# A decoder layer on one core: one projection part, a few context steps and the early loads and sums in another order

## The diff under test

On PE, in the pairs that are not the last of a batch, one part of the projection of v goes ahead of the eighth scores and one from ahead of the next pair's first scores to behind its second; in the tail the second half of the first output projection goes ahead of the fourth context group. VectorE takes the rests of the context in another order in the tail. On ScalarE the raw tiles of q and k weights are loaded for the pair after the next behind the second block of a pair, where they were loaded for the third next at its end; the sums of squares of raw tiles go behind other blocks, and those of w_out and the v weights leave the seventh and eighth blocks. No operation is added or taken away.

```diff
--- before.py
+++ after.py
@@ -41,15 +41,15 @@
 
 PE_BODY = """
     S2 P000+ P001+ P002+ S3 P003+ P010+ M1- S4 P011+ P012+ P013+ P100+ S5 P101+ P102+ P103+ P110+ M0 S6 WC++
-    P111+ P112+ P113+ S7 P200+ P201+ P202+ P203+ P210+ P211+ S0+ S1+ P212+ P213+
+    P111+ P112+ P113+ P200+ S7 P201+ P202+ P203+ P210+ S0+ S1+ P211+ P212+ P213+
 """
 DVE_BODY = """
     L70- L71- CL21 R0 X1 L00 L01 X2 R1 WL2+ L10 R2 X3 CL00+ L11 R3 OL1- X4 L20 L21 L30 L31 R4 CL01+
     X5 L40 L41 R5 CL10+ X6 OL0 WC++ L50 L51 R6 CL11+ X7 WL0++ L60 L61 R7 CL20+ X0+ WL1++
 """
 ACT_BODY = """
-    E00 E01 CH21 E10 E11 WN0++ E20 E21 WI2++ CH00+ WN1++ E30 E31 OH1- E40 E41 CH01+ E50 E51 CH10+ WN2++ OH0 E60 E61
-    CH11+ E70 E71 CH20+ WI0+++ WI1+++
+    E00 E01 CH21 E10 E11 WI0++ WI1++ E20 E21 WI2++ CH00+ E30 E31 OH1- WN0++ E40 E41 CH01+ WN1++ E50 E51 CH10+ WN2++ OH0
+    E60 E61 CH11+ E70 E71 CH20+
 """
 POOL_BODY = """
     WH2+ H00 H01 H10 H11 H20 H21 H30 H31 H40 H41 H50 H51 WH0++ H60 H61 WH1++ H70 H71
@@ -59,14 +59,14 @@
 """
 
 PE_TAIL = """
-    S2 S3 M1- S4 G0 S5 G1 M0 S6 G2 B00 S7 G3 B01 B10 B11 M1 B20 N0 B21 N1 B30 N2 B31 N3 B40 N4 B41 N5 B50 N6 B51 N7
+    S2 S3 M1- S4 G0 S5 G1 M0 S6 G2 B00 S7 B01 G3 B10 B11 M1 B20 N0 B21 N1 B30 N2 B31 N3 B40 N4 B41 N5 B50 N6 B51 N7
     B60 B61 B70 B71 Z00 Z01 Z10 Z11 Z20 Z21 Z30 F0 Z31 Z40 F1 D0 Z41 Z50 F2 D1 U0 Z51 Z60 F3 D2 U1 Z61 Z70 F4 D3 U2
     Z71 F5 D4 U3 P000+ P001+ P002+ P003+ P010+ P011+ P012+ P013+ F6 D5 U4 P100+ P101+ P102+ P103+ P110+ P111+
     P112+ P113+ F7 D6 U5 P200+ P201+ P202+ P203+ P210+ P211+ P212+ P213+ D7 U6 S0+ S1+ U7
 """
 DVE_TAIL = """
-    L70- L71- X1 CL21 R0 L00 L01 X2 R1 X3 L10 L11 R2 L20 L21 R3 KL JL0 OL1- X4 L30 L31 R4 QL0 JL1 X5 L40
-    L41 QL1 JL2 R5 OL0 X6 L50 L51 R6 QL2 JL3 X7 L60 L61 R7 QL3 RA0 L70 L71 RA1 LB0 OL1 CX0 LL0 LB1 CR0 RA2 CX1 CLO0
+    L70- L71- X1 CL21 R0 L00 L01 X2 R1 X3 KL L10 L11 R2 JL0 L20 L21 R3 OL1- X4 L30 L31 R4 QL0 JL1 X5 L40
+    L41 R5 JL2 QL1 OL0 X6 L50 L51 R6 QL2 JL3 X7 L60 L61 R7 RA0 L70 L71 QL3 RA1 LB0 OL1 CX0 LL0 LB1 CR0 RA2 CX1 CLO0
     LB2 CR1 CX2 LL1 CLO1 CR2 RA3 CX3 CLO2 LB3 CR3 CX4 CLO3 CR4 RA4 CX5 CLO4 LB4 CR5 CX6 CLO5 CR6 RA5 CX7 CLO6 LB5
     CR7 CLO7 RA6 LB6 AB0+ AB1+ AL0+ RA7 LB7 AL1+
     AB2+ XB0 TB0 LL2 AL2+ AB3+ TL0 LL3 XB1 TB1 AL3+ AB4+ TL1 LL4 XB2 TB2 GA0 AL4+ AB5+ GB0 TL2 LL5 XB3 TB3 GA1
@@ -75,7 +75,7 @@
     CL21+ WLO7 Y6 X0+ Y7
 """
 ACT_TAIL = """
-    E00 E01 CH21 E10 E11 E20 E21 KH JH0 E30 E31 OH1- E40 E41 QH0 JH1 E50 E51 QH1 JH2 OH0 E60 E61 QH2 JH3 E70 E71
+    E00 E01 CH21 E10 E11 E20 E21 KH JH0 E30 E31 OH1- E40 E41 QH0 JH1 E50 E51 JH2 QH1 OH0 E60 E61 QH2 JH3 E70 E71
     QH3 LX0 OH1 CE0 LX1 CE1 CE2 CE3 LX2 CE4 CE5 CE6 CE7 AX0+ AX1+ AX2+ TX0 LX3 AX3+ TX1
     LX4 AX4+ TX2 GE0 LX5 AX5+ TX3 GE1 WHI0 LX6 AX6+ TX4 GE2 WHI1 LX7 AX7+ TX5 GE3 WHI2 TX6 GE4 WHI3 TX7 GE5 WHI4
     CH00+ CH01+ GE6 WHI5 CH10+ CH11+ GE7 WHI6 CH20+ WHI7 CH21+
@@ -102,7 +102,7 @@
     CS CL20+ SC0 CF CL01+ CL11+ WC++ CL21+ X0+ WL0++ WL1++
 """
 ACT_START = """
-    AX0+ AX1+ AX2+ WN0+ AX3+ WN1+ AX4+ WN2+ AX5+ AX6+ AX7+ CH00+ CH10+ CH20+ CH01+ WN0++ WN1++ CH11+ WN2++ CH21+ WI0+++ WI1+++
+    AX0+ AX1+ AX2+ WN0+ AX3+ WN1+ AX4+ WN2+ AX5+ AX6+ AX7+ CH00+ CH10+ CH20+ CH01+ WN0++ WN1++ CH11+ WN2++ CH21+
 """
 POOL_START = """
     AS0+ AS1+ AH0+ AS2+ AH1+ AS3+ AH2+ AS4+ AH3+ WH0+ AS5+ AH4+ WH1+ AS6+ AH5+ WH2+ AS7+ AH6+ AH7+ CF WH0++ WH1++
@@ -119,8 +119,8 @@
     ("DVE", 3, "R0"): "SM", ("PE", 3, "S3"): "SC1", ("DVE", 3, "X2"): "SC1",
 }
 ONCE["SP", 0, "T0"] = "SI00 SI01 SI02"
-for e, (pair, at) in enumerate([(0, "E41"), (0, "E51"), (0, "E61"), (0, "E71")] + [
-        (pair, at) for pair in (1, 2) for at in ("E21", "E41", "E61", "E71")]):
+for e, (pair, at) in enumerate([(0, "E31"), (0, "E41"), (0, "E51")] + [
+        (pair, at) for pair in (1, 2) for at in ("E01", "E21", "E31", "E41", "E51")[:6 - pair]]):
     ONCE["ACT", pair, at] = f"SN{e:02d}" + (f" SI{e + 3:02d}" if e < 9 else "")
 for pair in range(3, 7):
     u, v = 2 * pair - 6, 2 * pair - 5
```

## The computation

```python
x = x + attn(layernorm(x), w_qkv, w_out)            # causal, 16 heads of 64
x = x + xattn(layernorm(x), ctx, Wq, bq, Wk, bk)    # logits (4, 1024, 1024), ctx (4, 1024, 512)
x = x + ffn(layernorm(x), ...)                      # 8 experts, one chosen per row

def attn(x, w_qkv, w_out):                          # x (4, 1024, 1024) f32
    q, k, v = split(x @ w_qkv)
    scores = where(causal, (q / 8) @ k.T, -1e10)
    return softmax(scores) @ v @ w_out

def xattn(t, ctx, Wq, bq, Wk, bk):
    query, key = ctx @ Wq.T + bq, ctx @ Wk.T + bk
    return t @ softmax(query @ key.T).T
```

## Where the time went without the edit

| what | value |
|---|---|
| median of three runs | 2569.07 us |
| profiled execution, time | 2571.34 us |
| its span | 2569.5 us |
| PE (TensorE matmul) busy | 2369.3 us (92%) |
| DVE (VectorE) busy | 1794.6 us (70%) |
| ACT (ScalarE) busy | 822.6 us (32%) |
| POOL (GpSimd) busy | 711.5 us (28%) |
| mean granted clock of PE | 0.979 of full speed |

### Its profile

How to read it: one execution, slowest core, us unless ns; L and a number is a source line. 1 busy time by engine, 2 the same in 40 slices (tenths; PEclk the granted TensorE clock), 3 DMA queues, 4 the chain that set the end, 5 groups by cost and what they waited for, 6 DMA issues and landing times.

```text
span 2569.5 us, 38106 instructions
## 1 busy us (share of the span) xinstructions
PE 2369.3 (92%) x14435; PEld 1166.7 (45%) x14435; DVE 1794.6 (70%) x3457; ACT 822.6 (32%) x1629; POOL 711.5 (28%) x981
## 2 busy tenths in 40 slices
PE   3888899799999999899999999989999999999997
PEld 1334444454444444454454444444454444445444
DVE  6667888666957777656876776775695767775567
ACT  2444443322124433321213333341122334342110
POOL 3232444224212222213412222222431222221230
PEclk9999999899999999999999999999999999999997
DMA  7598888966647778876746677786664786786643
GB/s 217 152 183 191 187 203 198 213 147 154 132 111 144 147 141 154 164 181 144 162 113 140 132 141 158 151 201 154 145 145 105 141 159 137 143 165 176 115 74 107
DMA packets 983131, 393.50 MB, mean 153 GB/s; under 512 B 936796, under 2 KB 946012, under 8 KB 982948
## 3 DMA queue, kind: packets, MB, share of 16 engines
q1 hardware_dynamic: 977908, 372.72, 67.9%
q10 hardware_dynamic: 5040, 18.35, 2.5%
HBM read 122.56 MB, written 33.55 MB: 61 GB/s over the span
## 4 chain that ended last, share of the span: by engine, by line
PE 65%; DVE 19%; DMA 6%; issue 4%; ACT 3%; POOL 2%; SPq 0%; ACTq 0%; DVEq 0%; POOLq 0%
PE ps_p L590 10%; PE ps_p L592 10%; PE ps_p L591 10%; PE ps_o L678 7%; PE ps_s L650 7%; PE ps_s L590 6%; PE ps_s L591 6%; PE ps_s L592 6%; DMA r<-pn 5%; DVE peak L970 3%; DVE pn L930 2%; DVE bn L935 2%; ACT probs L833 2%; PE ps_s L655 2%; DVE vn L1204 2%
## 5 line engine op out<-in xcount | busy, mean ns | idle before, releaser
L1225 POOL TENSOR_SCALAR pn<-probs,rden 128x640 f16<-128x640 f32 (+7 forms) x512 | 394.8, 784 | 1199.1 <-DVE rden L982 708.8
L833 ACT ACTIVATE probs<-ps_s,low,sizes 128x640 f32<-128x640 f32 (+7 forms) x512 | 421.3, 826 | 766.9 <-DVE low L973 622.0
L930 DVE SCALAR_TENSOR_TENSOR pn<-probs,rden,pn 128x640 f16<-128x640 f32 (+7 forms) x512 | 442.6, 901 | 135.2 <-POOL pn L1225 133.8
L590 PE MATMUL ps_p<-r,w 128*128 128x512 f16 x1344 | 511.6, 381 | 0.5 <-DVE qk L930 0.3
L591 PE MATMUL ps_p<-r,w 128*128 128x512 f16 x1344 | 511.4, 380 | 0.0
L592 PE MATMUL ps_p<-r,w 128*128 128x512 f16 x1344 | 511.2, 380 | 0.0
L970 DVE TENSOR_REDUCE peak<-ps_s 128x2 f32<-128x1280 f32 (+3 forms) x128 | 241.4, 1886 | 89.3 <-PE ps_s L655 88.8
L650 PE MATMUL ps_s<-qk 64*128 64x512 f16 (+3 forms) x2304 | 234.0, 327 | 67.7 <-ACT probs L833 61.3
L678 PE MATMUL ps_o<-r,vn 128*64 128x512 f16 (+3 forms) x2208 | 202.9, 340 | 33.7 <-issue 33.6
L592 PEld LDWEIGHTS ps_p<-r,w 128*128 128x128 f16 x1344 | 131.9, 98 | 160.0 <-issue 2.6
L590 PE MATMUL ps_s<-r,pn 128*128 128x512 f16 x512 | 194.3, 379 | 10.0 <-DMA pn<-pn 10.0
(11 more groups left out here) (191 smaller groups left out, 3465.7 us busy)
## 6 DMA issues: line engine op xcount, KB each, us to landing
w<-w_pairs SPq DMA_DIRECT2D x72, 512.0 KB, 4.0
r<-wo_pairs SPq DMA_DIRECT2D x16, 1024.0 KB, 6.0
w_raw<-in_x SPq DMA_DIRECT2D x32, 512.0 KB, 4.1
out<-r SPq DMA_DIRECT2D x32, 512.0 KB, 2.9
w_pairs<-w SPq DMA_DIRECT2D x24, 512.0 KB, 4.4
qk<-in_x SPq DMA_DIRECT2D x24, 512.0 KB, 4.5
w_raw<-in_ctx_t SPq DMA_DIRECT2D x16, 512.0 KB, 6.2
late<-in_w_out ACTq DMA_DIRECT2D x13, 512.0 KB, 4.0
```

The source lines that it names most:

```text
L590: pe.matmul(ps, lh, rh, start=start and k == ks[0], stop=False)
L833: act.activation(probs_part(q, j, w), ps_s[:, j, scores(q)], ACT.Exp, bias=low[:, n % 2, i:i + 1], scale=sc(n), accum_out=den[:, n % 2, i: ...
L930: dve.scalar_tensor_tensor(out=to, in0=bank, scalar=scale, in1=rounded, op0=ALU.mult, op1=ALU.subtract).then_inc(ok, 1)
L1225: pool.tensor_scalar(to, src, scale, 1.0, ALU.mult, ALU.mult).then_inc(ok, 1)
```

## A guess before measuring

TensorE (PE) was taken to bound the kernel, working 2369.3 of 2569.5 us, so only its waits could be won. Steady pairs 9, tails 13 and first batch 6 us gave 2569 - 28 = 2541, shaded to 2545 us, range 2531 to 2560.

## Measured

The edit hardly moved the run time (-0.34%).

The changed kernel took 2563.66 us (median of 20 runs, 2553.25 to 2570.16) beside 2572.64 us for the kernel before in the same comparison: a ratio of 0.9966, with a 95% interval of 0.9956 to 0.9977. It is faster by 9 us, a third of the forecast 28. The profiled executions lie closer together than the medians (spans of 2569.5 and 2566.1 us), so the spans tell where time went, and the medians how much.

A forecast was written before the change was run, and what follows sets the result against it.

The forecast's parts named there:

- the first batch: First batch: moved sums, loads no longer holding ScalarE and one more part cut a third of PE's 29.7 us wait; 6 us.
- The moved sums: First batch: sums taken off the last blocks, one of three gains counted together at 6 us, with no size of their own.
- The steady pairs: Later pairs not last of a batch: a v projection part covers the eighth scores' 0.80 us wait; 0.5 us in 18, 9 us.
- The new wait of 0 to 0.3 us: Steady pairs: the next pair's first scores wait this long for the eighth block's exponentials, with only four projection parts left between.
- The tails: Batch tails: waits for the heads' output and x1 shrink; 3.3 of 4.3 us counted in each of four, 13 us.
- The two waits that were counted: Tails: first context matmul waits 2.88 us for the heads' output, output projection 1.38 us for x1; 4.3 us together.
- The shade of 4 us: Whole kernel: 2541 raised to 2545 us, since eighth scores half a microsecond later also delay a pair's last transpose.
- the way to a slower kernel: Next scores and value matmuls each wait 0.5 us more than won in 28 pairs, tails gain nothing: about 2580 us; slower 0.04.

## Looking back

### Why the prediction was wrong

The direction was right. The time, 2563.66 us, lies above the range of 2531 to 2560, and the gain of 9 us is a third of the 28 in the sum.

**The cause of the small gain.** The change holds a gain of 37 us and a loss of 28. With the loads of the raw q and k tiles alone put back to the end of a pair, the kernel took 2533.21 us (ratio 0.9858 to before); with them where the change put them, 2563.66 us (0.9966). Issued behind the second block's exponentials, these 512 KB loads are in flight together with the last transpose of the pair before, for which the value matmuls (the product of the probabilities with v) wait. In the third pair of the first batch that transpose takes 17.9 us to land and not 8.4, and the value matmuls wait 11.06 us for it and not 1.25. The granted clock of TensorE falls to 1.2 GHz in that wait, and the group that waited takes 6.80 us and not 4.41. In the sixth pair the transpose takes 11.5 us and not 7.0, and the wait is 4.88 us, against 0.41. The whole loss is in the first batch: in the profiled executions the change loses 21.3 us up to the value matmuls of the first tail, where the kernel with the loads put back wins 11.2, and behind that place the change wins 24.7.

**The step that failed: the first batch, counted at 6 us won.** It held three gains (sums off the last blocks, loads that no longer hold ScalarE, one more part ahead of the third scores), less something for the transposes. It priced the moved loads only by the time that they take from ScalarE, and allowed some 4 us (a third of 29.7, less 6) for all that is given back to transposes; the new places of the raw loads alone cost 28. Nor did the gain come from where it was counted. With the raw loads put back the first batch does gain 11.2 us, but the waits for the exponentials are 31.8 us there and not a third less than 29.7, and the value matmuls' waits fall, from 20.9 to 10.3 us (60 to 560 us). The timeline of the kernel before had the warning: in its third pair three loads go out at 185.6 to 189.5 us, just ahead of the last transpose, and the value matmuls start 11.25 us after the eighth probabilities are ready (191.55 to 202.80), where in the fifth pair, with one load in the 8 us ahead, they start 7.6 us after (298.18 to 305.81).

**The moved sums were undersized.** They were in the same 6 us. With the raw loads at the pair's end, moving the sums of squares, those of w_out off the last two blocks and those of the raw tiles, gave some 14 us: 2547.61 us without the move, 2533.21 with it. No run moves the two kinds apart. The value matmuls wait 10.6 us less with it (16.4 to 5.8 in 80 to 430 us) and the scores wait no less, so the gain is in the transposes and not in ScalarE's time. Each sum of w_out issues the next load, and with the sums moved the loads are spread out; that this is the reason is argued from the timelines and not shown by a run of its own. With the raw loads in their new place, putting the sums of w_out back changed nothing that can be measured (2560.14 us, against 2563.66).

**The steady pairs, 0.5 us in each of 18, 9 us, held.** A pair takes 46.04 us and not 46.48. Added to the tails' lists, the projection part gave some 10 us (ratio 0.9953 to 0.9915, with intervals that overlap) and 11.7 us behind the first tail in the traces. The new wait of 0 to 0.3 us ahead of the next pair's first scores is not recorded in the later batches. In the first batch it is there and larger, 0.90 to 1.17 us in six pairs, and the part gained next to nothing there.

**The tails, 3.3 us in each of four, 13 us, held as a sum.** The tail lists alone took 13.6 us off (2559.10 us beside 2572.69). The first context matmul waits 0.37 us, not 2.88. That the number is so close is in part luck. The two waits that were counted, 17 us over four tails, were only 13.2 us in the four and fell to 2.0, the value matmuls took 3.1 us of it back (4 were allowed), and a wait that was not counted, for the rests of the context, fell by 7.2 us.

**The shade of 4 us and the way to a slower kernel** put the danger in eighth scores that come later and push the last transpose. (The 2580 us does not follow from its terms: 0.5 us in 28 pairs is 14 us or 2583, and for both waits 28 us or 2597.) Without the new places of the loads that does no harm: with the eighth scores as late and the raw loads put back, the value matmuls start 8.5 us after the probabilities in the third pair and 7.1 us in the sixth, as against 11.25 and 7.0 in the kernel before. Together with the new places of the loads it may: with these alone on the kernel before, the value matmuls of the third pair start 10.5 us behind the probabilities, and with the projection part and the tails' lists added 19.3 us.

The Trainium skill, "DMA: Bandwidth & Descriptors", section "Issuing engines are not separate DMA queues", says that DMAs started by different engines run on the same 16 DMA engines and interleave. The traces agree: with loads that ScalarE issues right behind a transpose that SyncE issues, the loads take 13.5 us and not 5.6, and the transpose 17.9 us and not 8.4.

What stays open is the size of the loss: the same loads cost 28 us with the sums moved, some 10 to 13 us with the sums of w_out in their old places (2547.61 to 2560.14 us; the raw tiles' sums differ between these two as well), and 6 to 8 us on the kernel before (2578.99 beside 2572.69). From the third to the seventh pair of the first batch the loss is nearly the same in the three cases, 14.0, 14.6 and 11.5 us in the profiled executions, with waits of 3.5, 4.8 and 3.4 to 4.9 us in the fourth to sixth pairs. The rest lies ahead of the third pair's value matmuls: 20.0 us lost, 3.3 lost and 7.1 won. There the older orders already pay for a collision of their own in the second and third pairs, and the long wait in the third pair (11.06 and 12.33 us, against 3.58) stands only in the two kernels with both the new loads and the projection part. Why they add up so is not shown. Executions of the changed kernel differ by 17 us among themselves (2553.25 to 2570.16), so one trace of each says where the loss is, not exactly how large.

### What to carry to other kernels

When a load is moved, find what is in flight at its new place, and who waits for that. That the queue that issues it is idle and that the tile is needed late say nothing of it: here two loads of 512 KB per pair, in six pairs, cost 28 of 37 us. Move one kind of thing at a time in a schedule of many lists: here a loss in one stage hid gains four times as large as the result. Of the three places tried for the loads, the best was the end of a pair. There they went out 8.0 and 3.1 us before the data of the last transpose were ready, and not 2.2 us behind them.

### What the runs showed of the hardware

- Plain loads issued right behind a DMA transpose go with a later landing of it. In the third pair of the changed kernel the last transpose took 17.9 us with four loads of 512 KB beside it, three of them issued behind it; with the raw loads put back it took 8.4 us, with three beside it, of which one was issued behind it. In the sixth pair it took 11.5 us with three loads issued behind it and 7.0 with none.
- A long wait is paid twice, as the clock falls in it. TensorE's granted clock fell to 1.2 GHz some 2 us into the wait of 11.06 us and stayed there for 13.7 us, some 5 of them behind the wait, and the next group took 6.80 us in place of 4.41. Behind a wait of only 3.50 us, in the fourth pair, the same group took 7.32 us. With the raw loads put back the waits were 1.25 us and less from the third to the seventh pair, and the same groups took 4.41 us each.
- SyncE's queue was held by the issue of the transpose of v for 11.19 us in the changed kernel, where two raw loads and the last transpose were in flight, and for 1.82 us with the raw loads put back, where the last transpose was in flight without them.
